# The opening of a fused transformer block: the first round's maxima and shift rows moved ahead of the gates and of the second chunk's projections

### Which function is being tuned?

```python
mod = (silu(c) @ wmod).reshape(2, 6, 1, 256)
sa, ca, ga, sb, cb, gb = (mod[:, i] for i in range(6))
ga = (2 * (ga >= 0) - 1) * maximum(abs(ga), 0.25)        # gb likewise
h = layernorm(x) * (1 + ca) + sa
q, k, v = h @ wq.T, h @ wk.T, h @ wv.T                   # 16 heads, 4 groups, width 16
att = softmax(where(causal, -inf, q k.T / 4))
x = x + ga * ((att @ v) @ wo.T)
h = layernorm(x) * (1 + cb) + sb
x = x + gb * (relu(h @ W1 + b1) @ W2 + b2)
```

### What was edited?

The maxima, negation and row transposes of round (0, 0) stand in the fixed intro, right behind the transposes of chunk 1. The key/value projection of chunk 1, its first query projection and the gates follow them. The second query projection and the values of chunk 1 move into round 1 of chunk 0, with the load of the output and down weights behind them. The load of chunk 2 stands behind the first rows, that of chunk 3 in the last round of chunk 0. The split of the up weights stands ahead of the transposes of chunk 1, and the scaling of the weights begins four units later (a unit is one key tile of one round).

```diff
-SCALE_BEGIN, SCALE_STEP = 5, 2
+SCALE_BEGIN, SCALE_STEP = 9, 2
...
+        if c == 0:
+            if g == 1:
+                pieces += fill("q", 1, DH)[1:] + fill("v", 1, 1) + [("middle", "q", 1, 1), ("load_back", 0)]
+            elif g == GROUPS - 1:
+                pieces += [("load", 3)]
...
-    intro = [("load", 0), ("load_raw", "qkv"), ("load_mod",), ("load", 1), ("load_raw", "up"), ("load", 2),
-             ("load", 3), ("ones",), ("load_back", 0)]
+    intro = [("load", 0), ("load_raw", "qkv"), ("load_mod",), ("load", 1), ("load_raw", "up"), ("ones",)]
...
-    intro += stats("xn1", 1) + fill("mod", 0, 2)[1:] + fill("gate", 0, B) + [("middle", "q", 0, 1)] + fill("xT", 1, DH) + [("gates",)]
-    intro += fill("kv", 1, 1)
-
-    begin = maxima(0, 0) + [("negmax", 0, 0), ("maxrows", 0, 0)]
-    begin += fill("q", 1, 1) + [("middle", "kv", 1, 0), ("split", "up"), ("middle", "q", 1, 0)]
-    begin += fill("q", 1, DH)[1:] + fill("v", 1, 1) + [("middle", "q", 1, 1)]
+    intro += [("middle", "q", 0, 1)] + stats("xn1", 1) + fill("mod", 0, 2)[1:] + fill("gate", 0, B) + [("split", "up")]
+    intro += fill("xT", 1, DH) + maxima(0, 0) + [("negmax", 0, 0), ("maxrows", 0, 0), ("load", 2)]
+
+    begin = fill("kv", 1, 1) + fill("q", 1, 1) + [("gates",), ("middle", "kv", 1, 0), ("middle", "q", 1, 0)]
```

### What did one profiled run look like?

One profiled execution on the slowest core, in us unless ns is written; L12 is line 12 of the kernel. 1 busy time (PEld: TensorE's weight loads), 2 busy tenths in 40 slices (PEclk: granted clock), 3 DMA queues, 4 the chain that ended last, 5 costly groups with the idle time before them and its releaser, 6 DMA issues.

```text
span 1147.9 us, 38350 instructions
## 1 busy us (share of the span) xinstructions
PE 1085.5 (95%) x16320; PEld 586.5 (51%) x16320; DVE 836.5 (73%) x2250; ACT 766.0 (67%) x1583; POOL 193.6 (17%) x351
## 2 busy tenths in 40 slices
PE   6588999999999999999989989999999999999978
PEld 5343555554555454544555645574555554454445
DVE  3789877978779898872667777798877988887020
ACT  5356775578764778777774577547876477877941
POOL 4342211112010112100241051111211001110020
PEclk9799999999999999999999999999999999999999
DMA  9600040104000004000122204000400000000000
GB/s 273 96 4 2 22 51 2 40 3 71 2 3 11 31 3 67 6 2 3 40 43 30 90 10 63 3 21 3 65 8 3 11 13 3 2 3 2 3 20 19
DMA packets 32379, 32.79 MB, mean 29 GB/s; under 512 B 4560, under 2 KB 31440, under 8 KB 32208
## 3 DMA queue, kind: packets, MB, share of 16 engines
q1 hardware_dynamic: 31664, 29.81, 13.4%
q10 hardware_dynamic: 544, 0.53, 0.1%
HBM read 10.10 MB, written 4.19 MB: 12 GB/s over the span
## 4 chain that ended last, share of the span: by engine, by line
PE 78%; ACT 11%; DVE 3%; issue 2%; POOL 1%; POOLq 0%; DVEq 0%; ACTq 0%
PE psum L1085 46%; PE psum L1124 19%; ACT probs L902 7%; PE psum L1091 4%; PE psum L1092 3%; PE psum L1093 3%; ACT xn L910 1%; DVE row_max L970 1%; PE psum L1191 1%; ACT hT L939 1%; PE psum L1173 1%; ACT h_part L942 1%; ACT o_sb L917 1%; DVE scratch L975 1%; PE psum L1195 1%
## 5 line engine op out<-in xcount | busy, mean ns | idle before, releaser
L902 ACT ACTIVATE probs<-psum 128x512 f32<-128x512 f32 (+3 forms) x1280 | 597.9, 540 | 258.2 <-PE psum L1085 254.7
L970 DVE TENSOR_REDUCE row_max<-psum 128x1 f32<-128x512 f32 x768 | 500.2, 684 | 71.7 <-PE psum L1085 68.7
L1085 PE MATMUL psum<-k_stack,q_stack 96*32 96x512 bf16 (+3 forms) x5120 | 403.5, 351 | 6.1 <-DVE rest L1048 2.1
L1085 PE MATMUL psum<-q_stack,k_stack 98*32 98x512 bf16 (+3 forms) x5120 | 390.6, 349 | 10.5 <-issue 5.5
L1124 PE MATMUL psum<-probs,values 128*32 128x512 f32 (+3 forms) x2560 | 295.8, 532 | 13.8 <-POOL probs L872 6.0
L975 DVE CUSTOM_DVE_ANT_0 scratch<-psum,causal 128x128 bf16<-128x128 f32 (+3 forms) x512 | 241.8, 483 | 63.0 <-issue 48.4
L1085 PEld LDWEIGHTS psum<-k_stack,q_stack 96*32 96x32 bf16 x5120 | 146.9, 96 | 191.2 <-issue 54.9
L872 POOL TENSOR_SCALAR_AFFINE_SELECT probs<-probs 128x256 f32<-128x256 f32 x256 | 103.3, 408 | 761.5 <-ACT probs L902 759.6
L1085 PEld LDWEIGHTS psum<-q_stack,k_stack 98*32 98x32 bf16 x5120 | 147.4, 96 | 161.1 <-issue 36.8
L1085 PE MATMUL psum<-wdown_g,relu 128*32 128x256 f32 x2048 | 131.8, 379 | 0.0
L1124 PEld LDWEIGHTS psum<-probs,values 128*32 128x32 f32 x2560 | 77.6, 110 | 65.4 <-ACT o_sb L917 13.5
(11 more groups left out here) (88 smaller groups left out, 596.8 us busy)
## 6 DMA issues: line engine op xcount, KB each, us to landing
q_stack<-part SPq DMA_DIRECT2D x96, 128.0 KB, 4.7
xs<-x SPq DMA_DIRECT2D x8, 512.0 KB, 3.8
out<-xs SPq DMA_DIRECT2D x16, 256.0 KB, 2.1
k_stack<-part SPq DMA_DIRECT2D x48, 64.0 KB, 3.3
wdown_g<-w_down SPq DMA_DIRECT2D x2, 1024.0 KB, 9.9
relu<-w_mod SPq DMA_DIRECT2D x1, 1024.0 KB, 7.8
probs<-w_up SPq DMA_DIRECT2D x1, 1024.0 KB, 10.4
relu<-w_mod ACTq DMA_DIRECT2D x1, 512.0 KB, 5.6
```

The source lines that it names most:

```text
L902: nc.scalar.activation(probs[:, u % PROBS, h, first:], psum[:, bank_of[step], first:], ACT.Exp, scale=SCALE).then_inc(s_exp, 1)
L970: nc.vector.tensor_reduce(to, psum[:, bank, :], AX_X, ALU.max).then_inc(s_max_free, 1)
L1085: last = nc.tensor.matmul(to[slices(t, VW)], w[:, slices(t, VW)], moving, start=start, stop=stop, skip_group_check=True)
```

### How long did it take before?

| | before |
|---|---|
| median of 3 runs | 1150.5 us (1148.92 to 1150.96) |
| profiled execution, its own time | 1149.57 us |
| its span in the profile | 1147.9 us |
| TensorE busy | 1085.5 us (95%) |
| VectorE busy | 836.5 us (73%) |
| ScalarE busy | 766.0 us (67%) |
| GpSimd busy | 193.6 us (17%) |
| chain that ended last, TensorE's share | 78% |

### What was expected?

The prediction took one chain to bound the kernel: first-round maxima on VectorE, negated rows through a DMA, first scores. Rows 5.9 us earlier, gates filling the transfer wait, about 6 us lasting: 1150.5 - 6 = 1144.5 us, range 1139.5 to 1149.5.

### Did it help?

New time over old: 1.0074, so slower.

The changed kernel took 1158.7 us, median of four runs (1158.22 to 1159.08), against 1150.24 us before in the same comparison: a ratio of 1.0074, 95% interval 1.0059 to 1.0089. It is 8.5 us slower. The profiled execution took 1158.22 us, its span is 1156.5 us against 1147.9.

What follows compares the result with a forecast made beforehand.

Steps and rivals of the forecast that it cites:

- The first scores come about 5.9 us sooner: Opening: rows ready near 42.5 us and issued at once, 5.9 us earlier; first scores near 47.6 us instead of 53.50.
- The first maximum: VectorE's opening: maxima from 33.2 us, not 31.3, because ScalarE's 1.90 us copy of the up weights holds the last low part.
- Sixteen maxima, negation and transpose: First round on VectorE: these alone take about 9.2 us, so the rows are ready near 42.5 us.
- The gates fill the wait for the rows' transfer: VectorE behind the first rows: the gates' 3.9 us do not vanish but fill the wait for that transfer.
- VectorE's idle time of 50 to 60 us goes, and 6 us last to the end: VectorE's idle 6.24 us there largely goes; TensorE's remaining work is unchanged, so about 6 us should last to the end.
- The way to a slower kernel: GpSimd's first scaling waits for weights loaded only in round 1, chunk 0's masks behind it, TensorE stops; slower: chance 0.08.
- smaller stalls: Stalls under 10 us at GpSimd's wait for the weights: the reason given for taking no more than 6 us gain.
- a stall of 10 us: TensorE stopped behind GpSimd's wait for the output and down weights: a 10 us stall would give 1154.5 us.

### Why was the prediction wrong?

The prediction was 1144.5 us, 6 us faster; the kernel took 1158.7 us, 8.5 us slower, outside the range and on the other side.

**The main cause is GpSimd's wait for the output and down weights.** The change issues their loads at 77.6 to 78.8 us, behind the query parts of the second chunk, and GpSimd asks for them at its first scaling, with nothing left to do from 80.5 us. They land at 86.2 us. The masks of the diagonal blocks stand behind the scaling in GpSimd's order, so TensorE waits 4.01 us for a mask, and VectorE then stands idle for 4.25 us. Counted at the negation of each round's row maxima, the lag behind the kernel before grows there from 2.9 to 8.1 us. Two opposite edits show the cause. With the loads issued early the kernel took 1154.76 us; with the loads left late and the scalings asked for five units (key tiles of a round) later it took 1152.45 us, although the same transfer then ran beside full work. So the wait alone is about 3.9 of the 8.5 us.

The other 2.3 us that the later scalings gave are not this wait. With the loads early a scaling still held VectorE's cast of the negated maxima of round (1, 0), the second chunk's first, for 1.25 us instead of 0.17, and TensorE's granted clock was 0.72 instead of 1.00 from 100 to 112 us. The changed kernel has the same stop. But so has the kernel before (1.16 us at 96.09 us, beside a scaling), with the clock at 1.00 through it. How much of the 2.3 us the change had cost, and how much is a gain that later scalings would have given the kernel before too, stays open.

Point by point:

- **The first scores come about 5.9 us sooner: right in the number, by errors that made up for each other.** They came 6.7 us sooner (46.79 against 53.50). The first maximum was put at 33.2 us, for a copy of 1.90 us on ScalarE ahead of it, and came at 34.26, since a subtraction on VectorE ahead of it (a low part) took 3.78 instead of 0.69 us beside one on GpSimd. Sixteen maxima, negation and transpose were put at about 9.2 us and took 7.9; the stretch that this was read from, 10.2 us less 1.8 us of other work, gives 8.4 even before its waits are taken off. The transfer of the rows was quicker, 4.6 us from issue to scores instead of 5.1.
- **The gates fill the wait for the rows' transfer: wrong, and with it the lead was gone.** VectorE, in its own order, takes two maxima of the second round, then waits 3.28 us for the projections that now stand ahead of the gates, and starts the gates at 47.75, after the rows have landed. The gates took 5.8 us there instead of 3.9, and a maximum of the second round, behind the gates on VectorE, stands ahead of the next scores on TensorE. So TensorE stopped for 5.93 us and went on at 54.11 us, where the kernel before began at 53.50; that kernel's VectorE had done ten maxima of the second round in the same wait. With the gates put back ahead of the maxima the first scores came 5.1 us later, the hole was gone, the second batch of scores started at 53.45 instead of 54.11 us, and the kernel took 1157.0 us, no more than the change.
- **VectorE's idle time of 50 to 60 us goes, and 6 us last to the end: right in that window, wrong to the end.** From 50 to 60 us VectorE's idle time fell from 6.24 to 1.28 us. But over the same work, from the end of the second chunk's low parts to the negation of round (1, 0), it rose: 10.7 us before (64.58 us from 31.29 to 95.87, busy 53.84), 13.5 us after (69.73, busy 56.25). The idle time moved, to the waits for the projections and to the wait for the weights, and VectorE's busy time grew by 2.4 us, 1.9 of it in the gates, which met operations of GpSimd. The lead was gone at the negation of the second round already (2.0 us late).
- **The way to a slower kernel: it was named, and left out of the sum.** "The output and down weights are loaded only in round 1, GpSimd waits for them in order" is what happened, with a wait of 5.90 us. The step that failed is that the sum has no term for this wait: it stands at a chance of 0.08 for slower, as "smaller stalls" inside a gain of 6 us, and as a stall of 10 us set against that whole gain, of which nothing was left. A size was at hand: in the kernel before the same weights had taken 10.9 us from issue to landing.

With the wait gone and the scalings later, about 2.2 us over the kernel before are left. Moving ScalarE's copy of the up weights behind its copies of the second chunk's transposes as well, which takes GpSimd's subtraction off VectorE's low part, gave 1149.52 us, level with the kernel before (ratio 1.0003, 0.9993 to 1.0013), with the first scores 7.8 us sooner than there. So these two edits together take the loss away, and first scores that come 7.8 us sooner bring nothing measurable. That this is the worth of the early rows alone is not shown, since the later scalings also spare a cast that the kernel before pays for.

One part stays open: the second query projection of the second chunk, now in round 1, leaves VectorE idle for 2.28 us before it takes its part at 72.11 us, and the lag grows from 2.0 to 4.4 us between the negations around it, but shrinks to 2.9 by the next negation. It was not tried alone.

### What carries over to other kernels?

A later load is only free if every reader in order behind it is later still: before you delay one, follow the engine that waits for it, price issue, queue and landing against the time of the first use, and look at what else stands behind that wait in the same queue. Here the waiting work (scaling weights) was not urgent, the masks behind it were.

When the first item of a stream is pulled ahead, ask what the second one needs. Here VectorE had the same work to do either way, and first scores that came sooner only made a hole behind themselves.

When an edit takes a cost away, look for the same cost in the kernel before: the held cast stood in both, so what its going gave is not all the change's loss.

### What did the runs show of the hardware?

VectorE operations on SBUF operands were held until a GpSimd operation beside them had ended. This is the changed kernel's row of the low parts (ns: least, median, longest):

```profile
L1069 DVE TENSOR_TENSOR h_part<-hT,h_part x4: 679/693/3777, 13.7 to 33.7; 128x512 fp32r<-128x512 f32 x4
```

Three of the four take about 0.69 us; the one beside GpSimd's subtraction (28.67 to 33.18 us) takes 3.78, from 29.96 to 33.74. One operation of the gates, with a tensor and a constant as inputs, took 4.87 instead of 0.69 us beside the same subtraction (31.69 to 36.75 us) in the run with the copy of the up weights later and the gates ahead of the maxima. The cast of the negated maxima took 1.25 us in the changed kernel and 1.16 in the kernel before, beside a scaling, and 0.17 with the scalings later. The maxima themselves, which read PSUM and one SBUF operand, kept their 0.28 to 0.68 us beside the subtraction when, with the copy of the up weights later, it ran at 34.09 to 38.62 us. The Trainium skill, page "SBUF — State Buffer", section "Who interferes with whom", has VectorE and GpSimd share one port pair under an exclusive lock, so that an operation with two SBUF inputs, against a GpSimd operation that reads SBUF, or one in a two-port mode, waits for a whole GpSimd operation that came first, and one with at most one SBUF input outside those modes does not. The rows of the low part and of the maxima agree; whether the gates' operation and the cast ran in a two-port mode no run here shows.

TensorE's granted clock fell at the stops of the changed kernel. Over the wait for the weights, with TensorE busy 5.92 of 10.14 us, it was 0.76; from 90 to 92 us it was 0.50, the lower of its two levels (1.2 GHz), and from 94 to 106 us 1.00 (2.4 GHz). From 104 to 106 us TensorE was busy 0.28 of 2 us, behind the held cast, and from 107 to 109 us the clock was 0.50 again, with TensorE busy all the time. In the kernel before TensorE was busy 0.75 of 2 us behind the same cast, from 96 to 98 us, and the clock stayed at 1.00. The mean over the whole execution goes with the times: 0.988 in the profile before, 0.982 in all four runs of the changed kernel, 0.984 in the profile with the loads early and 0.987 in the one with the scalings later. What the clock costs by itself was not measured apart.
